# Two transformer layers on one core: from two program stages to one pipeline of sixteen samples

## The chip, the cores and the metric

The kernel runs on one core of a Trainium2 chip. The metric is the device time in microseconds (us) of one execution. A core has a TensorE for matmuls (PE in the profile, its weight loads PEld), VectorE (DVE), ScalarE (ACT), GpSimd (POOL) and SyncE (SP), which here only issues transfers. Each engine works through its own instructions in order, and they wait for each other by semaphores.

## The reference, cut to what matters

The input is 8 samples of 1024 tokens and 256 channels. A first block (layer norm with modulation, causal attention with 16 heads, gate) makes `x`. Then, with `h` the normalised and modulated `x`, two layers follow each other over all 8 samples, and a gate and a sum end it:

```python
def _layer(x, wqkv, qs, ksc, wo, lg, lb, w1, b1, w2, b2):
    h = shift_token(x)                     # half of the channels move on by a token
    q, k, v = split(h @ wqkv)              # 8 heads of 64
    q = l2norm(q) * qs
    k = l2norm(k) * ksc
    q, k = rotary_xpos(q, k)
    o = local_attention(q, k, v)           # windows of 128 tokens, this one and the one before
    x = x + o @ wo
    h = (shift_token(x) - mu) / sqrt(var + 1e-5) * lg + lb
    a, g = split(h @ w1 + b1)              # 682 channels each
    return x + (a * gelu(g)) @ w2 + b2
for l in range(2):
    x = _layer(x, wqkv[l], q_scale[l], ..., b2[l])
x = x_block1 + gb * x
```

Each layer has weights, scales and biases of its own. A sample's second layer needs only that sample's first.

## The kernel before, in words

`build` makes four stages by `stage`: the modulation, the first attention block (tiles `a_...`), and `layer_stage` twice (tiles `b_...`; the profile merges the names of the two layers). A stage is a `nc.Block` of its own: all engines enter it together and leave it together, and `clear` then resets the semaphores.

`layer_stage` is a software pipeline, laid out by `Frame`. Its unit of time is the step `g`, half a window of 128 tokens: 16 steps to a sample, 128 to the 8 samples (64 windows, 32 units of two windows). Every operation of window `w` has its step: q and k are projected at `2w-3` (`PROJECT_AT`), rotated and turned at `2w-2` (`ROTATE_AT`), v projected and scores made at `2w` and `2w+1`, the output projection follows at `2w+3` (`OUT_AT`). Every operation of unit `u` too: moments at `4u+6`, `hT` at `4u+7`, the first feed-forward product and the gelu at `4u+8` (`AG_AT`), the second product at `4u+10` (`W2_AT`), the sum and the store at `4u+11` (`ADD_AT`). Steps run from -4 to 135 in each layer. Each engine has a loop over `g` (`for g in frame.range`) with the same steps, and within a step the order is that of the code. The matmuls take float32 in parts (`three`, L1844): hi by hi, hi by lo, lo by hi, so every weight and activation is split into a hi part (ACT copies it) and a lo part (DVE subtracts).

What the change and the prediction touch:

- The start of each layer. SP issues all loads (L1501 to L1528): wqkv into the idle buffers `e` and `v`, w1 into `fr` and `ag`, wo into `qk`, w2 into `ag` and `hs`, the rotary tables `tab`, the small vectors, the first sample `fl`. ACT splits seven pieces (L1682), DVE makes their lo parts (L2014). Before the first projection is taken, ACT waits for all of them:

```python
if g == PROJECT_AT:
    act.wait_ge(lo_split, len(pieces))
    act.wait_ge(small_loaded, 16 * NSMALL)
```

- POOL multiplies the tables by the layer's scales (L1597, four multiplies), after which `rotation_products` (L2033 and L2037, DVE) can run. POOL then adds the two products (`add_turned`, L1609), scales k (`scale_k`, L1615), and multiplies the attention weights (`share_out`, L1624).
- DVE takes the row maxima of the scores (`row_tops`, L2064), ACT the exponentials (L1730). PE projects q (L1844, bank p), turns the rotated q and k (`turn_qk`, L1880), turns the weights (L1909).
- SP loads `fl` of the next sample, shifts rows into `hs` (`shift_rows`, L1534 and L1537) and stores a unit (L1555).

## Time and profile before

| what | value |
|---|---|
| median of 3 runs | 4214.67 us (4213.24 to 4216.29) |
| the profiled execution's own time | 4225.78 us |
| its span, first to last instruction | 4223.9 us |
| PE busy | 3783.4 us, 90% of the span |
| DVE, ACT, POOL busy | 73%, 62%, 45% |
| mean granted clock of PE | 0.954 |
| stage of the first layer | starts at 1474.16 us |
| stage of the second layer | starts at 2845.80 us |

[...] In the timeline a row is start, duration, engine, line, operation and tiles; in brackets stands the idle time of the engine before it, and what ended it.

### The profile page before, as it was taken

Reading aid. Unit: us, or ns where it says so; the run is one execution under the profiler, and the core shown is the slowest. Engines: PE = TensorE matmul, PEld = TensorE weight load, DVE = VectorE, ACT = ScalarE, POOL = GpSimd, SP = SyncE. Lnnn points to the kernel's source line nnn. Section 1 sums busy time; section 2 is a strip of 40 time slices with the busy share of each in tenths; the row PEclk is TensorE's granted clock in tenths of the full one; section 3 lists DMA queues with packets and bytes.
Section 4 is the critical chain, followed back from the end, with each engine's and each line's share of the span. In section 5 each row is a group of like instructions: output and inputs, shape, how many; then the busy total and the mean of one; then the engine's idle time right before and its main releaser. Section 6 shows DMA issues by size and latency. Waiting matters only on the chain. (4 is left out here: it accounts for less than half of the span.)

```text
span 4223.9 us, 88004 instructions
## 1 busy us (share of the span) xinstructions
PE 3783.4 (90%) x33070; PEld 2915.1 (69%) x33070; DVE 3073.9 (73%) x7221; ACT 2616.6 (62%) x5752; POOL 1883.9 (45%) x1453
## 2 busy tenths in 40 slices
PE   4899999999998569999999999976999999999997
PEld 2454544545444358888888888865888888888886
DVE  5577777777776367777877877736788788788884
ACT  1455555555554357777777777745777777777774
POOL 1212322322332135555555555533665656656664
PEclk7799999999998779999999999987999999999998
DMA  4334254244341110000000000001000000000000
GB/s 128 86 67 119 64 115 117 54 111 104 71 122 43 38 57 14 20 19 15 20 17 17 19 15 20 12 28 55 22 26 22 26 23 27 26 23 24 23 24 21
DMA packets 145443, 195.93 MB, mean 46 GB/s; under 512 B 21532, under 2 KB 119544, under 8 KB 145024
## 3 DMA queue, kind: packets, MB, share of 16 engines
q1 hardware_dynamic: 145024, 190.31, 17.6%
q8 instruction: 267, 4.37, 0.4%
q14 instruction: 152, 1.25, 0.1%
HBM read 113.66 MB, written 67.16 MB: 43 GB/s over the span
## 5 line engine op out<-in xcount | busy, mean ns | idle before, releaser
L728 ACT ACTIVATE a_e_t<-a_ring 128x1024 f32<-128x1024 f32 (+3 forms) x768 | 610.9, 809 | 530.3 <-PE a_ring L869 367.7
L1050 DVE TENSOR_REDUCE a_mx<-a_ring 128x2 f32<-128x1024 f32 (+3 forms) x768 | 724.6, 956 | 236.9 <-PE a_ring L869 118.7
L1624 POOL TENSOR_TENSOR b_e<-b_e,b_share 128x512 f32<-128x512 f32 (+1 forms) x512 | 503.9, 987 | 792.3 <-DVE b_share L2072 791.9
L1730 ACT ACTIVATE b_e<-b_e,b_bias 128x256 f32<-128x256 f32 (+1 forms) x1024 | 494.2, 486 | 155.2 <-DVE b_bias L2064 154.2
L2064 DVE CUSTOM_DVE_ANT_0 b_e<-b_bank_s,b_mask,b_inv 128x256 f32<-128x256 f32 (+1 forms) x1024 | 415.8, 460 | 42.3 <-PE b_bank_s L1898 42.3
L1609 POOL TENSOR_TENSOR b_qk_rot<-b_qk_rot,b_rot 128x512 f32<-128x512 f32 x256 | 350.1, 1377 | 142.5 <-DVE b_rot L2037 142.5
L1740 ACT ACTIVATE b_e_t<-b_bank_et 128x512 f32<-128x512 f32 (+1 forms) x512 | 287.3, 561 | 200.5 <-PE b_bank_et L1909 200.1
L882 PE MATMUL a_ring<-a_k_st,a_q_st 48*128 48x512 f32 (+3 forms) x1536 | 330.1, 427 | 78.3 <-ACT a_e_t L728 41.6
L907 PE MATMUL a_ring<-a_q_st,a_k_st 50*128 50x512 f32 (+3 forms) x1536 | 341.0, 442 | 35.9 <-ACT a_e_t L728 13.2
L907 PEld LDWEIGHTS a_ring<-a_q_st,a_k_st 50*128 50x128 f32 x1536 | 147.7, 189 | 296.3 <-issue 147.5
L1909 PE MATMUL b_bank_et<-b_ident,b_e 128*128 128x128 f32 x1920 | 311.4, 282 | 44.9 <-ACT b_e_t L1740 44.9
L924 PE MATMUL a_outp<-a_e_t,a_v_t 128*32 128x512 f32 (+3 forms) x3072 | 340.4, 516 | 12.4 <-ACT a_e_t L728 7.3
L1909 PEld LDWEIGHTS b_bank_et<-b_ident,b_e 128*128 128x128 f32 x1920 | 217.1, 141 | 141.0 <-issue 114.6
L1844 PE MATMUL b_bank_m<-b_h_t_hi,b_w_hi 128*128 128x256 f32 x1024 | 295.9, 289 | 18.9 <-DVE b_ag L2143 12.7
L1844 PE MATMUL b_bank_m<-b_h_t_hi,b_w_lo 128*128 128x256 f32 x1024 | 287.9, 281 | 0.0
L1844 PE MATMUL b_bank_m<-b_h_t_lo,b_w_hi 128*128 128x256 f32 x1024 | 287.8, 281 | 0.0
L2033 DVE TENSOR_TENSOR b_qk_rot<-b_qk,b_tab 128x512 f32<-128x512 f32 x256 | 264.1, 1032 | 26.1 <-ACT b_qk L1699 17.7
L1924 PE MATMUL b_bank_ot<-b_e_t,b_v 128*64 128x128 f32 x3840 | 282.0, 285 | 0.0
L1642 POOL TENSOR_TENSOR b_hid_lo<-b_ag,b_hid_hi 128x768 fp32r<-128x768 f32 x128 | 236.5, 1847 | 90.4 <-ACT b_hid_hi L1778 90.4
L1844 PE MATMUL b_bank_p<-b_wqkv_hi,b_turned_hi 128*128 128x512 f32 x512 | 227.9, 445 | 23.8 <-DVE b_turned_lo L2023 23.8
L882 PEld LDWEIGHTS a_ring<-a_k_st,a_q_st 48*128 48x128 f32 x1536 | 152.5, 195 | 131.5 <-ACT a_e_t L728 78.9
L1924 PEld LDWEIGHTS b_bank_ot<-b_e_t,b_v 128*64 128x64 f32 x3840 | 219.4, 138 | 33.4 <-issue 1.8
(237 smaller groups left out, 11057.5 us busy)
## 6 DMA issues: line engine op xcount, KB each, us to landing
a_q_st<-a_parts_q SPq DMA_DIRECT2D x192, 128.0 KB, 4.7
a_k_st<-a_parts_k SPq DMA_DIRECT2D x192, 128.0 KB, 7.4
a_parts_q<-a_qk_p SPq DMA_DIRECT2D x16, 1024.0 KB, 8.0
a_parts_k<-a_qk_p SPq DMA_DIRECT2D x16, 1024.0 KB, 8.2
b_fl<-f_rows SPq DMA_DIRECT2D x64, 256.0 KB, 4.1
a_xl<-in_L_attn_x SPq DMA_DIRECT2D x9, 1024.0 KB, 5.3
a_x<-in_L_attn_x SPq DMA_DIRECT2D x8, 1024.0 KB, 8.5
x_rows<-a_x SPq DMA_DIRECT2D x8, 1024.0 KB, 4.6
```

Of the source, the lines that this page charges most:

```text
L728: act.activation(e_t[:, step % 2, 2 * pair:2 * pair + 2, 0:cols], slot[:, :].rearrange("p (h t) -> p h t", h=2)[:, :, 0:cols], ACT.Exp).th ...
L882: mm = pe.matmul(slot[:, 512 * r:512 * r + cols], q_st[rows, 2 * g + pair, t * P:(t + 1) * P], k_st[rows, 2 * g + pair, 512 * piece:512 * ...
L907: mm = pe.matmul(slot[:, 512 * r:512 * r + cols], k_st[rows, 2 * g + pair, s * P:(s + 1) * P], q_st[rows, 2 * g + pair, lo:lo + cols], sta ...
L924: mm = pe.matmul(outp[32 * h:32 * h + VW, lo:512], v_t[:, s, 4 * g + h, :], e_t[:, (g * NSTEP + n) % 2, h, 0:512 - lo], start=(s == 0), st ...
L1050: dve.reduce_max(mx[:, g % 2, :, pair, piece, t:t + 1], slot[:, :].rearrange("p (r c) -> p r c", r=2)[:, :, 0:cols], AX.X)\
L1609: pool.tensor_tensor(qk_rot[:, a, :, :], qk_rot[:, a, :, :], rot[:, a, :, :], ALU.add)\
L1624: pool.tensor_tensor(weights, weights, share[:, h % SPS, 2 * j:2 * j + 2].unsqueeze(2) .broadcast_to([P, 2, 2 * WIN - lo]), ALU.mult).then ...
L1730: ins = act.activation(weights, weights, ACT.Exp, scale=-1.0, bias=bias[:, h % SPS, at:at + 1], accum_out=total[:, h % SPS, at:at + 1])
L1844: mm = pe.matmul(out, lhs(a), rhs(b), start=(first and j == 0), stop=(last and j == 2))
L1909: mm = pe.transpose(bank["et"][:, at:at + WIN], e[:, h % 2, j, hh, b * WIN:(b + 1) * WIN], ident[:, :])
L1924: mm = pe.matmul(bank["ot"][D2 * hh:D2 * (hh + 1), p * WIN:(p + 1) * WIN], v[:, u % 3, 2 * p + hh, :], e_t[:, j, 2 * hh + b, :], start=(b ...
L2064: dve.tensor_tensor_reduce(out=e[:, h % 2, j, hh, lo:], in0=bank[f"s{hh}"][:, 2 * WIN * j + lo:2 * WIN * (j + 1)], in1=mask[:, int(w % NWI ...
```

## The change

The two layers become one stage, `layers_stage`, over sixteen samples: `Frame` gets 128 windows and 64 units, and its steps run from -4 to 263. Step `128 + g` of it is the second layer's step `g`. `layer_stage` only collects the arguments and calls it once. The weights keep one set of hi and lo tiles, which the second layer's overwrite when the first layer's last use of them is over.

The weights come in 11 pieces (`PIECES`). Each has a step at which SP loads it and a step at which ACT and DVE split it, the same in both layers: `qk0` and `qk1` (the q and k columns of wqkv, 128x1024 each) -4 and -4; `v` (128x1024) -2 and -1; `wo` (128x1024) 2 and 3; four pieces of w1 (128x682 each) 4 and 5, 6 and 7, two at a time; w2 in three (768, 512 and 256 columns, the last on 42 partitions) 8 and 9. The raw data go through `qk`, `rot` and `sq`, which are idle between the sums of squares of a window and the next window's projections; the `square` and the rotation of the next window wait for the split. In odd steps the split stands ahead of the second exponentials on ACT and of the second `shares` on DVE, in even steps at the end of the step.

The second layer's tables are loaded into `tab` at step 124, after the first layer's last rotation, ahead of `qk0` and `qk1`, and POOL multiplies them at step 125, behind `share_out` and ahead of `add_turned`. Its `ln_g`, `ln_b`, `b1`, `b2` are loaded at step 133, each behind the first layer's last use. The waits for all pieces and all vectors at the start are gone; each consumer waits for its own piece. The padding of w1 and w2 is set to zero once, in the hi and lo tiles.

```diff
--- before.py
+++ after.py
@@ -1226,6 +1226,7 @@
...
         plain = lambda name: sems.enter_context(nc.semaphore(f"{pre}_{name}"))
-        frame = Frame(turns)
+        frame = Frame(turns * len(weights))
...
-        w1_raw = [x[:, 0:2 * HPAD].rearrange("p (a n) -> p a n", a=2) for x in (fr_flat, ag_flat)]
-        wqkv_raw = [flat(e[:, :, :, :, :], "g n h s")[:, 0:3 * INNER], flat(v[:, :, :, :], "w h d")]
-        wo_raw = flat(qk[:, :, :, :], "a h d").rearrange("p (k c) -> p k c", c=C)
-        w2_raw = ag_flat[:, 2 * HPAD:2 * HPAD + (HK - 1) * C].rearrange("p (k c) -> p k c", c=C)
-        w2_tail = flat(hs[:, 0:2, :], "t c")
-        pieces = [(wqkv_raw[n], wqkv_p[0][:, n, :], wqkv_p[1][:, n, :]) for n in range(CK)]
-        pieces += [(w1_raw[n], w1_p[0][:, n, :, :], w1_p[1][:, n, :, :]) for n in range(CK)]
-        pieces += [(w2_tail, w2_p[0][:, HK - 1, :], w2_p[1][:, HK - 1, :]),
-                   (wo_raw, wo_p[0][:, :, :], wo_p[1][:, :, :]),
-                   (w2_raw, w2_p[0][:, 0:HK - 1, :], w2_p[1][:, 0:HK - 1, :])]
...
+        qk_hi, qk_lo = (x[:, :, 0:2 * INNER] for x in wqkv_p)
+        v_hi, v_lo = (x[:, :, 2 * INNER:3 * INNER] for x in wqkv_p)
+        flat = lambda x, names: x.rearrange(f"p {names} -> p ({names})")
+        in_qk, in_rot = flat(qk[:, :, :, :], "a h d"), flat(rot[:, :, :, :], "a h d")
+        in_sq = flat(sq[:, :, :], "h d")
...
+        pieces = {}
+        pieces["qk0"] = (-4, -4, in_qk, qk_hi[:, 0, :], qk_lo[:, 0, :],
+                         lambda w: w["wqkv"][0:P, 0:2 * INNER])
+        pieces["qk1"] = (-4, -4, in_rot, qk_hi[:, 1, :], qk_lo[:, 1, :],
+                         lambda w: w["wqkv"][P:2 * P, 0:2 * INNER])
+        pieces["v"] = (-2, -1, part_of(in_sq, CK, INNER), v_hi, v_lo,
+                       lambda w: whole(w["wqkv"][:, 2 * INNER:3 * INNER]))
+        pieces["wo"] = (2, 3, part_of(in_sq, PAIRS, C), wo_p[0][:, :, :], wo_p[1][:, :, :], lambda w: whole(w["wo"]))
+        for n, at in ((0, 4), (1, 6)):
+            for a, raw in ((0, in_sq), (1, in_rot)):
+                pieces[f"w1{n}{a}"] = (at, at + 1, raw[:, 0:HID], w1_p[0][:, n, a, 0:HID], w1_p[1][:, n, a, 0:HID],
+                                       lambda w, n=n, a=a: w["w1"][n * P:(n + 1) * P, a * HID:(a + 1) * HID])
+        pieces["w2a"] = (8, 9, part_of(in_sq, 3, C), w2_p[0][:, 0:3, :], w2_p[1][:, 0:3, :],
+                         lambda w: whole(w["w2"][0:3 * P, :]))
...
+        def splits(g, which):
+
+            for layer in range(len(weights)):
+                for n, name in enumerate(order):
+                    if g == layer * turns * SPS + pieces[name][which]:
+                        yield layer, name, layer * len(order) + n
+
+        def weights_split(eng, name, w):
+
+            eng.wait_ge(lo_split, w // (turns * NWIN) * len(order) + order.index(name) + 1)
         def _(sp):
-            for n in range(CK):
-                sp.dma_start(wqkv_raw[n], wqkv[n * P:(n + 1) * P, :]).then_inc(raw_loaded[n], 16)
+            def load_pieces(g):
+                for layer, name, n in splits(g, 0):
+                    raw, w = pieces[name][2], layer * turns * NWIN
+                    if name == "qk0":
+                        reached(sp, turned_parts, 2 * w)
+                        reached(sp, squared, w)
+                    elif name == "qk1":
+                        reached(sp, summed_parts, 2 * w)
+                    elif name in ("v", "wo", "w100", "w110", "w2a"):
+                        sp.wait_ge(summed, (g - ROTATE_AT) // SPW + 1)
+                    else:
+                        sp.wait_ge(summed_parts, 2 * ((g - ROTATE_AT) // SPW + 1))
+                    sp.dma_start(raw, pieces[name][5](weights[layer])).then_inc(raw_loaded[name], 16)
...
+            def load_tables(layer):
+                sp.dma_start(qk_scale[:, 0, :], weights[layer]["q_scale"].partition_broadcast(P)).then_inc(tab_loaded, 16)
+                sp.dma_start(qk_scale[:, 1, :], weights[layer]["k_scale"].partition_broadcast(P)).then_inc(tab_loaded, 16)
+                for n in range(4):
+                    sp.dma_start(tab[:, n // 2, n % 2, :, :], tables[n].rearrange("(p w) d -> p w d", p=P))\
+                      .then_inc(tab_loaded, 16)
...
+            def next_layer(g):
+
+                for layer in range(1, len(weights)):
+                    at, u = g - layer * turns * SPS, layer * layer_units - 1
+                    if at == ROTATE_AT - 2:
+                        sp.wait_ge(turned_parts, 2 * layer * turns * NWIN)
+                        load_tables(layer)
+                    if at == NORM_AT - 2:
+                        taken(sp, ("hT", u))
+                        load_norm(layer)
+                        for m in range(HK):
+                            taken(sp, ("ag", u, m))
+                        reached(sp, b2_added, u + 1)
+                        load_bias(layer)
+
+            load_pieces(-4)
...
-            sp.wait_ge(stage_zero, 4)
-            for n in range(CK):
...
+            load_tables(0)
...
+            sp.wait_ge(const_made, n_const)
+            load_norm(0)
+            load_bias(0)
...
+                if w % UNIT == UNIT - 1 and i < turns * len(weights):
+                    reached(sp, f_stored[u % NU], i % turns + 1 if i >= turns else 0, 16)
...
+                next_layer(g)
+                if g > -4:
+                    load_pieces(g)
...
-            pool.wait_ge(tab_loaded, 16 * NTAB)
-            for a in range(2):
-                scales = qk_scale[:, a, :].rearrange("p (r d) -> p r d", r=2)
-                for r, view in ((0, scales), (1, scales[:, ::-1, :])):
-                    t = tab[:, a, r, :, :].rearrange("p w (r d) -> p w r d", r=2)
-                    pool.tensor_tensor(t, t, view.unsqueeze(1).broadcast_to([P, NWIN, 2, D2 // 2]), ALU.mult)\
-                        .then_inc(tab_made, 1)
...
+            def make_tables(layer):
+                pool.wait_ge(tab_loaded, 16 * NTAB * (layer + 1))
+                for a in range(2):
+                    scales = qk_scale[:, a, :].rearrange("p (r d) -> p r d", r=2)
+                    for r, view in ((0, scales), (1, scales[:, ::-1, :])):
+                        t = tab[:, a, r, :, :].rearrange("p w (r d) -> p w r d", r=2)
+                        pool.tensor_tensor(t, t, view.unsqueeze(1).broadcast_to([P, NWIN, 2, D2 // 2]), ALU.mult)\
+                            .then_inc(tab_made, 1)
...
+                    if w % (turns * NWIN) == 0:
+                        make_tables(w // (turns * NWIN))
                     add_turned(w)
...
-            for n, (raw, hi, lo) in enumerate(pieces):
-                act.wait_ge(raw_loaded[n], 16 * n_loads[n])
-                act.activation(hi, raw, ACT.Copy).then_inc(hi_split, 1)
+            def split_hi(layer, name, n):
+                act.wait_ge(raw_loaded[name], 16 * (layer + 1))
+                act.activation(pieces[name][3], pieces[name][2], ACT.Copy).then_inc(hi_split, 1)
+
...
-                if g == PROJECT_AT:
-                    act.wait_ge(lo_split, len(pieces))
-                    act.wait_ge(small_loaded, 16 * NSMALL)
...
+                if g % SPW:
+                    for layer, name, n in splits(g, 1):
+                        split_hi(layer, name, n)
...
-                    if w == 0:
-                        pe.wait_ge(lo_split, CK)
+                    if w % (turns * NWIN) == 0:
+                        weights_split(pe, "qk1", w)
...
-                        dve.wait_ge(const_made, n_const)
-                        dve.wait_ge(tab_made, 4)
-                        dve.wait_ge(small_loaded, 16 * NSMALL)
+                    if w % (turns * NWIN) == 0:
+                        dve.wait_ge(tab_made, 4 * (w // (turns * NWIN) + 1))
+                        weights_split(dve, "qk1", w)
+                    for layer, name, n in splits(g, 1):
+                        dve.wait_ge(lo_split, n + 1)
                     rotation_products(w)
+                if g % SPW == 0:
+                    for layer, name, n in splits(g, 1):
+                        split_lo(name, n)
+
...
+        layers_stage(nc, sems, pre, f_ins, f_outs, tables, all_weights, mod_dram, x1_dram, turns)
```

On SP, the start of the second layer was, before (the rows from the last store of the first layer on; `x2` and `x4` are repeated issues):

```order
L1555 DMA f_rows<-b_fr 128x2x256 x2
L1352 UNCONDITIONAL_BRANCH
L49 UNCONDITIONAL_BRANCH
L52 ISA x15
L48 UNCONDITIONAL_BRANCH
L1498 UNCONDITIONAL_BRANCH
L1501 DMA b_e<-in_L_ffn_wqkv 128x1536
L1501 DMA b_v<-in_L_ffn_wqkv 128x1536
L1503 DMA b_fl<-f_rows 128x2x256 x2
L1504 DMA b_qk_scale<-in_L_ffn_q_scale 128x64
L1505 DMA b_qk_scale<-in_L_ffn_k_scale 128x64
L1509 DMA b_fr<-in_L_ffn_w 128x682 x2
```

In the changed kernel the same loads stand in the running pipeline, here from step 124 (the first two rows are window 60's shift of rows) to step 127:

```order
L1590 DMA b_hs<-b_fr 127x128
L1593 DMA b_hs<-b_fr 1x16x8
L1540 DMA b_qk_scale<-in_L_ffn_q_scale 128x64
L1541 DMA b_qk_scale<-in_L_ffn_k_scale 128x64
L1543 DMA b_tab<-rotary_tables 128x512 x4
L1537 DMA b_qk<-in_L_ffn_wqkv 128x1024
L1537 DMA b_rot<-in_L_ffn_wqkv 128x1024
L1590 DMA b_hs<-b_fr 127x128
L1593 DMA b_hs<-b_fr 1x16x8
L1597 DMA b_fl<-f_rows 128x2x256
L1537 DMA b_sq<-in_L_ffn_wqkv 128x2x512
L1612 DMA f_rows<-b_fr 128x2x256
```

The end of the first stage and its branches are gone; the tables and two pieces of weights have moved between two shifts of rows.

On POOL, before, the second layer began with its constants and the tables, with nothing else to do:

```order
L1588 AFFINE_SELECT b_mask<-b_mask 128x256
L1597 TENSOR_TENSOR b_tab<-b_tab,b_qk_scale 128x512 x4
L1601 MEMSET b_hs 1x128
L1609 TENSOR_TENSOR b_qk_rot<-b_qk_rot,b_rot 128x512 x2
L1615 TENSOR_TENSOR b_qk_rot<-b_qk_rot,b_inv 128x512
```

Now the four table multiplies (L1660) stand in step 125, between `share_out` (L1682) and `add_turned` (L1667); the first row here ends step 124, the last row is step 126's `scale_k`:

```order
L1701 TENSOR_TENSOR b_hid_lo<-b_ag,b_hid_hi 128x768
L1682 TENSOR_TENSOR b_e<-b_e,b_share 128x512 x2
L1660 TENSOR_TENSOR b_tab<-b_tab,b_qk_scale 128x512 x4
L1667 TENSOR_TENSOR b_qk_rot<-b_qk_rot,b_rot 128x512 x2
L1701 TENSOR_TENSOR b_hid_lo<-b_ag,b_hid_hi 128x768
L1682 TENSOR_TENSOR b_e<-b_e,b_share 128x512 x2
L1673 TENSOR_TENSOR b_qk_rot<-b_qk_rot,b_inv 128x512
```

Everything in these rows but the tables stood in this order in every sample before.

## Rows read from the trace of the kernel before

**Rows 1.** Windows; columns are length, then busy (count) per engine, granted clock, DMA share, GB/s.

```profile
2600.00:2700.00 100.00, 96.66 (x823) 85.92 (x822) 79.08 (x219) 74.71 (x188) 54.33 (x45) 1.00 0.05 15
2780.00:2850.00 70.00, 44.21 (x327) 41.00 (x325) 18.59 (x60) 21.20 (x41) 17.42 (x21) 0.82 0.08 29
2850.00:2870.00 20.00, 5.06 (x15) 4.05 (x16) 11.28 (x9) 10.85 (x11) 5.10 (x5) 0.50 0.88 290
```

**Rows 2.** Timeline of SP: stores of units; before 2900 us first layer, then second.

```profile
1899.18 0.36 SPq L1555 DMA_DIRECT2D f_rows<-b_fr  x1
2543.73 0.37 SPq L1555 DMA_DIRECT2D f_rows<-b_fr  x1
...
3284.65 0.38 SPq L1555 DMA_DIRECT2D out<-b_fr  x1
3446.70 0.38 SPq L1555 DMA_DIRECT2D out<-b_fr  x1
3931.91 0.38 SPq L1555 DMA_DIRECT2D out<-b_fr  x1
```

**Rows 3.** Timeline, start of the first layer: PE, ACT, POOL, DVE.

```profile
1482.25 1.94 PE L1854 MATMUL b_bank_s<-b_ident,b_fl 128*128 128x128 f32 x8 [30.45 <-DMA b_fl<-f_rows]
1478.97 1.48 ACT L1682 ACTIVATE b_wqkv_hi<-b_e 128x1536 fp32r<-128x1536 f32 x1 [20.89 <-DMA b_e<-in_L_ffn_wqkv]
1496.46 0.77 PE L1844 MATMUL b_bank_p<-b_wqkv_hi,b_turned_hi 128*128 128x512 f32 x1 [12.27 <-DVE b_turned_lo L2023]
1494.37 4.97 POOL L1597 TENSOR_TENSOR b_tab<-b_tab,b_qk_scale 128x512 f32<-128x512 f32 x4 [16.99 <-DMA b_tab<-rotary_tables]
1500.21 0.69 DVE L2033 TENSOR_TENSOR b_qk_rot<-b_qk,b_tab 128x512 f32<-128x512 f32 x1 [3.90 <-ACT b_qk L1699]
```

**Rows 4.** Lines L1682 and L2014, the splits of 128x1024; durations are min/median/max.

```profile
L1682 ACT ACTIVATE b_wo_hi<-b_qk x2: 1039/1040/1040, 1490.0 to 2860.4; 128x1024 fp32r<-128x1024 f32 x2
L2014 DVE TENSOR_TENSOR b_wo_lo<-b_qk,b_wo_hi x2: 1216/1218/1219, 1491.8 to 2862.2; 128x1024 fp32r<-128x1024 f32 x2
```

**Rows 5.** DMA issues, start of the second layer; the last number is us to landing.

```profile
b_e<-in_L_ffn_wqkv SPq DMA_DIRECT2D x1, 768.0 KB, 4.1
b_tab<-rotary_tables SPq DMA_DIRECT2D x4, 256.0 KB, 7.8
```

**Rows 6.** Timeline of the first layer's steps 108 to 110: SP, DVE, ACT, PE, POOL.

```profile
2594.46 0.99 SPq L1537 DMA_DIRECT2D b_hs<-b_fr  x1
2606.17 0.48 DVE L2064 CUSTOM_DVE_ANT_0 b_e<-b_bank_s,b_mask,b_inv 128x256 f32<-128x256 f32 x1 [0.77 <-PE b_bank_s L1898]
2606.70 0.51 ACT L1730 ACTIVATE b_e<-b_e,b_bias 128x256 f32<-128x256 f32 x1
2607.55 0.48 PE L1844 MATMUL b_bank_p<-b_wqkv_hi,b_turned_hi 128*128 128x512 f32 x1
2610.17 1.04 POOL L1624 TENSOR_TENSOR b_e<-b_e,b_share 128x512 f32<-128x512 f32 x1 [0.49 <-DVE b_share L2072]
2610.51 1.24 DVE L2033 TENSOR_TENSOR b_qk_rot<-b_qk,b_tab 128x512 f32<-128x512 f32 x1
2614.57 0.47 DVE L2064 CUSTOM_DVE_ANT_0 b_e<-b_bank_s,b_mask,b_inv 128x256 f32<-128x256 f32 x1
2620.42 1.05 POOL L1615 TENSOR_TENSOR b_qk_rot<-b_qk_rot,b_inv 128x512 f32<-128x512 f32 x1 [0.38 <-DVE b_inv L2051]
2621.52 0.66 PE L1880 MATMUL b_bank_t<-b_ident,b_qk_rot 128*128 128x128 f32 x4
```

**Rows 7.** Timeline of PE in the first layer's filling, step 4.

```profile
1554.11 0.66 PE L1880 MATMUL b_bank_t<-b_ident,b_qk_rot 128*128 128x128 f32 x4 [2.66 <-POOL b_qk_rot L1615]
```

**Rows 8.** Line L2037, the second rotation product on DVE.

```profile
L2037 DVE TENSOR_TENSOR b_rot<-b_qk,b_tab x256: 676/679/1777, 1500.8 to 4127.0; 128x512 f32<-128x512 f32 x128
```

**Rows 9.** Timeline and windows of PE where it waits and its clock falls.

```profile
2785.49 0.63 PE L1909 MATMUL b_bank_et<-b_ident,b_e 128*128 128x128 f32 x4 [2.04 <-ACT b_e_t L1740]
2785.00:2790.00 5.00, 4.01 (x26) 0.73 0.00 0
```

More of the change, by code:

```diff
@@ L1228 @@
 PROJECT_AT, ROTATE_AT = -3, -2
+PIECES = ("qk0", "qk1", "v", "wo", "w100", "w101", "w110", "w111", "w2a", "w2b", "w2c")
 MOMENTS_AT, NORM_AT, AG_AT, W2_AT, ADD_AT = 6, 7, 8, 10, 11
@@ L1342, in step, with layers_stage @@
         self.eng.wait_ge(self.sem, self.n)
-def layer_stage(nc, sems, pre, f_in, f_out, tables, wqkv, qs, ks, wo, lg, lb, w1, b1, w2, b2, mod_dram, x1_dram, turns,
-                final):
+def layers_stage(nc, sems, pre, f_in, f_out, tables, weights, mod_dram, x1_dram, turns):
     with ExitStack() as ctx:
@@ L1420, in layer_stage @@
         stage_zero = plain("stage_zero")
-        raw_loaded = [plain(f"raw_loaded{n}") for n in range(7)]
+        raw_loaded = {name: plain(f"raw_loaded_{name}") for name in PIECES}
         hi_split = plain("hi_split")
         lo_split = plain("lo_split")
-        small_loaded = plain("small_loaded")
+        norm_loaded = plain("norm_loaded")
+        bias_loaded = plain("bias_loaded")
         tab_loaded = plain("tab_loaded")
@@ L1674, in _ @@
                 u = frame.unit(g, ADD_AT)
-                if u is not None and final:
+                if u is not None and u >= first_final:
                     finish(u)
@@ L1946, in first_products @@
             def first_products(u, m):
-                if u == 0 and m == 0:
-                    pe.wait_ge(lo_split, len(pieces))
+                if u % layer_units == 0 and m == 0:
+                    weights_split(pe, "w111", UNIT * u)
                 pe.wait_ge(h_lo, u + 1)
@@ L2179, in _ @@
                     values_lo(out)
+                if g % SPW:
+                    for layer, name, n in splits(g, 1):
+                        split_lo(name, n)
                 if h is not None:
```

138 lines of the change are left out of this document (79 added, 59 removed).

## The prediction

> **What bounds the kernel now.** I read the page's busy shares first, then the windows by stretch, then the timeline of SP for the pace, then the timelines of the engines around the two starts. In the middle of a layer PE is busy 96.66 of 100 us at a granted clock of 1.00, DVE 79.08, ACT 74.71 [rows 1]: PE's stream sets the pace, and the other engines matter where PE waits for them. Between the layers it is different: from 2780 to 2850 us PE is busy 44 of 70 us, from 2850 to 2870 us 5 of 20 us at clock 0.50 [rows 1]. This is the first layer's pipeline running empty, a stage's end, all loads and splits, and the second pipeline filling up. The change removes it. Steps say the same: 2 times 140 steps become 268.
>
> **What the removal is worth.** The stores of SP give it without a model of the drain. Units 7 and 23 of the first layer are four samples apart and 2543.73 - 1899.18 = 644.6 us: 161.1 us a sample. In the second layer 3931.91 - 3284.65 = 647.3 us, 161.8 us a sample [rows 2]. From unit 23 of the first layer to unit 11 of the second are 20 units, five samples, all in the full pipeline where there is no break: 2 x 161.1 + 3 x 161.8 = 807.6 us. They took 3446.70 - 2543.73 = 903.0 us [rows 2]. **Term A: -95.4 us**, if the joined pipeline ran at full pace across the border. It includes the branches, the semaphore clearing, the last store's landing and the slow clock. How far it does not run at full pace are terms D and E.
>
> **Term B, the start of the first layer.** Before, the first projection starts at 1496.46 us, behind all seven lo splits, though `fl` is turned from 1482.25 us on; the tables are loaded behind about 5.6 MB and are scaled from 1494.37 us for 4.97 us, and the first rotation starts at 1500.21 us [rows 3]. Now `qk0`, `qk1` (1.0 MB) and `fl` come first, then the tables. `fl` had 2.0 MB up to it and now 1.5, worth 1.4 us at about 0.35 MB a us (5.3 MB landed between the first piece at 1478.97 us and the tables at 1494.37 us [rows 3]). So: transposes at 1480.9, 1.9 us of them, 0.6 us for ACT's copy, then two hi splits of 1.04 us, the last lo split of 1.22 us [rows 4]: projection at about 1487.1 us. It takes 3.0 us at the low clock and its copy 0.6 us: rotation at 1490.7 us. The tables, with 2.5 MB up to them, land at about 1485 us and are scaled by 1490.5 us. Both chains agree: 9.5 us earlier. If the tables land as late after issue as before (7.8 us [rows 5]) it is 7 us; if DMA is faster, the projection's chain still holds it, at 11. **Term B: -9.5 us (-6 to -11).**
>
> **Term C, the other pieces in the first layer's filling.** Each odd step with pieces now has ACT's hi split ahead of the second exponentials and DVE's lo split behind it. By the 1.04 us and 1.22 us for 1024 columns [rows 4], a pair of w1 pieces (1364 columns) costs ACT 1.4 and DVE 1.7 us, w2 (1536) 1.6 and 2.0 us. While DVE makes the lo part of one, ACT makes the next, so what DVE's rotation is put back by is about one DVE sum less the time it idles there. In the filling, kT on PE waits for the chain rotation, `add_turned`, sums, `scale_k`: PE stood 2.66 us for it in step 4 [rows 7]. So a delay of the rotation there goes straight to PE. v: loaded when the first sums are done, lands in about 4 us (a 768 KB load took 4.1 [rows 5]), just before it is wanted: 0.3. wo: 0.9. First pair of w1, step 5: 1.4. Second pair, step 7, lies beside PE's long feed-forward step 8: 0.3. w2, step 9: 1.5. **Term C: +4.4 us.** Bounds: nothing if DVE's idle takes all of it, and 14 us (6312 columns serially on both engines).
>
> **Term D, the border itself, steps 124 to 126.** These are the steps 108 to 110 of the sample before, 16 steps earlier, so I lay the new work into their rows. At the end of step 108 ACT is free at 2606.7 [rows 6]; SP's queue is free behind the shift of rows at 2595.5 us [rows 6] and issues tables and both pieces (2.1 MB, eight issues, some 4 us), so they have landed by 2604 or 2605 us: no wait for DMA. Two hi splits end at 2608.7 us, the second lo split at 2610.1 us. `row_tops`, at 2606.17 before [rows 6], starts 3.9 us late; so do the exponentials, and `share_out`, whose second multiply stood at 2610.17 [rows 6], ends at 2615.1 us. Only then POOL scales the tables, for the 4.97 us of [rows 3], until 2620.1 us. DVE's rotation of the second layer's first window stood at 2610.51 [rows 6] and waits for them: 9.6 us late, and behind it on DVE wait the `row_tops` of step 110 (2614.57 before [rows 6]). PE meanwhile: q's projection (2607.55 before [rows 6]) waits 2.6 us for the lo split, the turned weights 3.2 us. In step 110 it has scores, values and v's projection, then waits 2.4 us for q's rotation, and some 2 us for `hid_lo`, which POOL makes behind the tables. Last, kT: POOL's `scale_k` ends at 2621.47 before and PE takes kT at 2621.52 [rows 6], without slack; it is now at 2630.7 us. PE cannot catch up, being the bound. **+9.3 us.** Bounds: 3.9 if the tables cost nothing more, some 18 if loads land late as well, as they would if each of them took the 7.8 us of [rows 5] behind the other.
>
> **Term E, the second layer's other pieces**, now in a full pipeline. In odd steps with `g` = 3 mod 4 the next step is PE's longest and covers them: v, wo, second w1 pair, 0.3 each. In those with 1 mod 4 kT follows without slack: w1's first pair 1.4, w2 1.9. **+4.2 us** (0 to 14). The seven small loads at step 133 take SP about 7.5 us in its queue. They can start when DVE is through step 132, as at 2606 us, and the next shift of rows follows the `row_tops` of step 134, as at 2616 us (2614.57 and four of them [rows 6]): nothing, and if that cover fails, up to 4 us, since the moments wait for `hs`.
>
> **Term F, the clock.** [...]
>
> The waits added to the steps (`bias_loaded`, `norm_loaded`, `f_stored`) are long fulfilled: nothing; their cover is the sample between load and use.
>
> **Sum:** -95.4 - 9.5 + 4.4 + 9.3 + 4.2 + 1.5 = -85.5 us against the profiled execution's own 4225.8 us: 4140 us there. That execution is 11.1 us above the median of the runs shown; against 4214.7 us the sum gives **4129 us**.
>
> [...] DVE's second product runs between 676 and 1777 ns for the same shape [rows 8], slow beside POOL. [...]
>
> **The rivals.**
> 1. *The border is nearly free.* If PE has more slack than I laid out, D shrinks to 3.9 and C and E to half: -95.4 - 9.5 + 2.2 + 3.9 + 2.1 = -96.7, 4118 us. For it: PE's rows of step 110 have work that does not hang on the rotation. Against: kT's lack of slack. Chance 0.17.
> 2. *Splits and border cost more.* Each of some 20 lo splits stretched by up to 1.1 us by POOL (1777 less 676 ns [rows 8]), of which half reaches PE, is +11; late loads at the border +6; clock +5: -63, 4151 us. Chance 0.18.
> 3. *The clock oscillates at the border and in the filling.* PE at 0.50 for a further 20 to 30 us costs 10 to 15 us: 4141 us. [...] Chance 0.08, and inside the range.
> 4. *Slower than before.* PE's clock in the second layer is full only because of the pause between the layers. Without it the clock is held below 1.00 in 1290 us of full pipeline. It decides from a loss of 85.5 us, 6.6% of that, a mean granted clock of about 0.93; at 0.90 the kernel takes some 4270 us. For it: only that the trace has no two layers without a pause. Against: the granted clock is 1.00 at 2600 to 2700 us, after more than a thousand us of full pipeline [rows 1]. Chance 0.02.
> 5. *The join does not happen*: some wait of the second layer's first sample for the first layer's last. The loads wait for that sample's own store, seven samples ago, and the weights for their last use. Then A is gone: 4210 us. Chance 0.01.
>
> **The numbers.** My forecast, 4129 with 4121 to 4139 as its own range, has 0.54. Rivals 1 to 3 are all on the same side. The range from 4111 to 4153 us takes in the bounds of B to F short of all being bad at once, and holds about 0.85. A measurement of this kernel tells some 0.2%, 8 us, from no change. Faster 0.96, within it 0.01, slower 0.03.
>
> **What would show it.** In the changed profile: the stores of the first layer's unit 23 and the second's unit 11 lie 807.6 + 15 = 823 us apart (806 to 812: rival 1; over 830: rival 2). The first rotation comes about 9.5 us earlier after the stage's start. At the border DVE stands some 5 us before the first rotation, released by POOL's tables, and PE before kT. The pace away from the border stays 161.1 and 161.8 us a sample; a second layer slower than 162.5 us would make the forecast wrong by rival 4, and DMA as the releaser of the splits at step 124 would make term D wrong.

## The result and the profile after

The changed kernel takes 4151.4 us (median of 4, 4146.5 to 4158.4), the one before 4214.0 in the same rounds: ratio 0.9856, 95% interval 0.9834 to 0.9878. In a second set of rounds the ratio was 0.9841 (0.9822 to 0.9859), 67 us less. It is faster, and the forecast, 85.5 us less, was too good by 19 to 25 us: 4151.4 us lies outside the forecast's own range (4121 to 4139 us), though inside the wide one (4111 to 4153 us). (One execution of the run without the small loads, below, had a granted clock of 0.82 and is left out.)

The page of the changed kernel, its head and first part:

```profile
span 4154.3 us, 88049 instructions
PE 3759.8 (91%) x33070; PEld 2895.4 (70%) x33070; DVE 3079.0 (74%) x7229; ACT 2612.0 (63%) x5759; POOL 1887.2 (45%) x1444
```

The spans of the two profiled executions differ by 4223.9 - 4154.3 = 69.6 us. The stores on SP that answer to [rows 2], units 23, 31, 32 (the second layer's 0) and 43 (its 11):

```profile
2538.94 0.37 SPq L1612 DMA_DIRECT2D f_rows<-b_fr  x1
...
2875.07 0.38 SPq L1612 DMA_DIRECT2D f_rows<-b_fr  x1
...
2932.26 0.39 SPq L1612 DMA_DIRECT2D out<-b_fr  x1
...
3376.98 0.38 SPq L1612 DMA_DIRECT2D out<-b_fr  x1
```

Units 23 and 43 are 838.0 us apart. The forecast had 823, and "over 830" was to be rival 2. Taken so, the border costs 30 us where 15 were expected, and the worst place is between units 31 and 32, 57.2 us instead of 40.8. But PE has hardly a wait there. The windows of the changed kernel (columns as in [rows 1]):

```profile
2741.00:2791.00 50.00, 41.77 (x341) 36.38 (x340) 34.64 (x93) 32.16 (x77) 27.41 (x22) 0.97 0.20 68
...
2832.00:2875.00 43.00, 39.79 (x340) 34.94 (x339) 35.21 (x92) 32.42 (x78) 22.91 (x18) 1.00 0.19 52
2875.00:2932.00 57.00, 51.98 (x435) 45.43 (x434) 47.32 (x126) 42.68 (x108) 31.60 (x25) 1.00 0.08 25
2932.00:2973.00 41.00, 39.96 (x342) 35.37 (x341) 33.23 (x92) 30.83 (x77) 24.92 (x21) 1.00 0.08 24
```

The 57 us hold 435 matmuls, and a unit has 340: more work lies between these two stores, and only a few us more of waiting (at the last row's pace 435 matmuls take some 52 us). So a store is no fixed point of the pipeline. The timelines of DVE (`add_unit`), POOL (`finish`) and SP show why, first the kernel before, at unit 23 and at the second layer's unit 11:

```profile
2543.02 0.69 DVE L2154 TENSOR_TENSOR b_fr<-b_bank_m,b_fr 128x512 f32<-128x512 f32 x1
...
3432.40 0.68 DVE L2154 TENSOR_TENSOR b_fr<-b_bank_m,b_fr 128x512 f32<-128x512 f32 x1
3444.01 1.30 POOL L1650 TENSOR_TENSOR b_fr<-b_fr,b_gate_r 128x512 f32<-128x512 f32 x1
3445.38 1.29 POOL L1652 TENSOR_TENSOR b_fr<-b_fr,b_x_l 128x512 f32<-128x512 f32 x1
```

then the changed one:

```profile
2538.23 0.68 DVE L2234 TENSOR_TENSOR b_fr<-b_bank_m,b_fr 128x512 f32<-128x512 f32 x1
...
3362.68 0.68 DVE L2234 TENSOR_TENSOR b_fr<-b_bank_m,b_fr 128x512 f32<-128x512 f32 x1
3374.29 1.30 POOL L1710 TENSOR_TENSOR b_fr<-b_fr,b_gate_r 128x512 f32<-128x512 f32 x1
3375.66 1.29 POOL L1712 TENSOR_TENSOR b_fr<-b_fr,b_x_l 128x512 f32<-128x512 f32 x1
```

The first layer's store follows `add_unit` by 0.71 us (2543.73 in [rows 2]), the second's by 14.30 (3446.70), since `finish` comes last in POOL's step and the store behind it. From one layer to the other, 13.6 us of that lag are in the distance of the stores, in both kernels. Between the two `add_unit` there are 3432.40 - 2543.02 = 889.4 us before and 3362.68 - 2538.23 = 824.5 us after. All distances below are between `add_unit` rows on DVE.

### The profile page after: what moved, and what is told of

It reads as the page before. It is cut to its first block, busy times and chain, and to the rows that moved or that the text cites. A ratio compares the mean times of both kernels' runs of the same rounds, so it can differ in the third digit from the quotient of the medians.

```text
span 4154.3 us, 88049 instructions
## 1 busy us (share of the span) xinstructions
PE 3759.8 (91%) x33070; PEld 2895.4 (70%) x33070; DVE 3079.0 (74%) x7229; ACT 2612.0 (63%) x5759; POOL 1887.2 (45%) x1444
## 4 chain that ended last, share of the span: by engine, by line
PE 24%; DVE 14%; ACT 12%; DMA 8%; issue 5%; POOL 0%; DVEq 0%; SPq 0%; POOLq 0%; ACTq 0%
PE b_bank_m L1914 10%; DMA b_hs<-b_fr 8%; PE b_bank_p L1914 5%; ACT b_e L1794 4%; DVE b_e L2142 3%; PE b_bank_et L1979 2%; PE b_bank_t L1914 2%; DVE b_qk_rot L2111 2%; ACT L1837 2%; DVE b_rot L2115 2%; PE b_bank_ot L1994 2%; PE b_bank_s L1968 1%; ACT b_e_t L1804 1%; DVE b_ag L2206 1%; ACT b_ag L1829 1%
## 5 line engine op out<-in xcount | busy, mean ns | idle before, releaser
L1682 POOL TENSOR_TENSOR b_e<-b_e,b_share 128x512 f32<-128x512 f32 (+1 forms) x512 | 505.9, 991 | 801.2 <-DVE b_share L2150 801.1
L1667 POOL TENSOR_TENSOR b_qk_rot<-b_qk_rot,b_rot 128x512 f32<-128x512 f32 x256 | 351.7, 1384 | 130.1 <-DVE b_rot L2115 130.1
L907 PE MATMUL a_ring<-a_q_st,a_k_st 50*128 50x512 f32 (+3 forms) x1536 | 340.0, 441 | 40.7 <-ACT a_e_t L728 13.7
L2115 DVE TENSOR_TENSOR b_rot<-b_qk,b_tab 128x512 f32<-128x512 f32 x256 | 247.8, 968 | 0.0
```

The costliest lines, as they stand in the source:

```text
L907: mm = pe.matmul(slot[:, 512 * r:512 * r + cols], k_st[rows, 2 * g + pair, s * P:(s + 1) * P], q_st[rows, 2 * g + pair, lo:lo + cols], sta ...
L1667: pool.tensor_tensor(qk_rot[:, a, :, :], qk_rot[:, a, :, :], rot[:, a, :, :], ALU.add)\
L1682: pool.tensor_tensor(weights, weights, share[:, h % SPS, 2 * j:2 * j + 2].unsqueeze(2) .broadcast_to([P, 2, 2 * WIN - lo]), ALU.mult).then ...
```

## The experiments

"Stage start" is the issue of the stage's first load on SP (1474.16 us before, 1471.47 after). The whole time scatters with the stages ahead of it, which no run edits: in the traces below the stage starts anywhere from 1454.45 to 1474.97 us. Distances inside the stage repeat much better, and the verdicts rest on them. The times are medians; "no small loads" has its time from the first of its two runs (three executions) and its distances from the trace of the second, a single execution of 4160.6 us. In us, worked out from the rows of each trace:

| kernel | start to unit 7 | unit 28 to 29 | 29 to 30 | 30 to 31 | 31 to 32 | unit 23 to 43 | time |
|---|---|---|---|---|---|---|---|
| before | 424.3 | | | | | 889.4 | 4214.0 |
| changed | 422.5 | 50.1 | 40.7 | 43.4 | 43.6 | 824.5 | 4151.4 |
| changed, again | 421.2 | 50.1 | 40.8 | 43.5 | 43.8 | 824.4 | 4151.8 |
| bare border | 421.8 | 40.8 | 38.9 | 40.8 | 40.8 | 808.3 | 4137.3 |
| no reload | 421.6 | 46.0 | 38.9 | 40.8 | 40.8 | 813.4 | 4139.8 |
| no small loads | 421.7 | 50.0 | 40.7 | 43.4 | 43.7 | 825.3 | 4144.5 |
| tables early | 422.6 | 46.2 | 40.6 | 43.4 | 43.8 | 821.0 | 4148.5 |
| tops first | 423.6 | 45.4 | 40.8 | 43.6 | 43.8 | 820.7 | 4147.8 |
| three early | 421.5 | 46.3 | 40.8 | 43.4 | 43.8 | 821.3 | 4144.2 |
| border tuned | 423.2 | 46.2 | 40.6 | 43.5 | 43.8 | 821.0 | 4148.7 |
| fill spread | 418.6 | 46.2 | 40.7 | 43.5 | 43.6 | 821.1 | 4143.0 |
| lo on POOL | 429.0 | 46.0 | 42.9 | 47.0 | 48.2 | 830.6 | 4166.6 |
| both moves | 430.2 | 45.4 | 42.8 | 47.5 | 48.2 | 830.2 | 4166.6 |

### What a border without anything for the second layer costs

```diff
-            for layer in range(len(weights)):
+            for layer in range(1):
                 for n, name in enumerate(order):
...
-                    if w % (turns * NWIN) == 0:
-                        make_tables(w // (turns * NWIN))
+                    if w == 0:
+                        make_tables(0)
```

`next_layer` is empty too, and the waits count one layer's loads.

> Leaves out all that is loaded, split or scaled for the second layer (pieces, tables, small loads), so that it computes with the first layer's weights and tables: the seamless border. Theory 1: 17 us less than the changed kernel, about 4135 us; w2 of unit 23 to w2 of unit 43 on PE takes 808 us, while the stores of the same units lie 821 us apart, since the second layer's store lies behind POOL's finish and the first's does not. Theory 2 (term A of the forecast was right at -95.4 us): 30 us less, about 4121 us, and 808 us between the stores.

DVE's `add_unit` of units 23 and 43 in the bare border:

```profile
2538.16 0.68 DVE L2225 TENSOR_TENSOR b_fr<-b_bank_m,b_fr 128x512 f32<-128x512 f32 x1
...
3346.44 0.68 DVE L2225 TENSOR_TENSOR b_fr<-b_bank_m,b_fr 128x512 f32<-128x512 f32 x1
```

808.3 us, against the 807.6 that the forecast took for a seamless border. The stores of the same trace, 2538.87 and 3360.75, are 821.9 apart, as theory 1 had it: it holds. The median time, 4137.3 us, is 14 us under the changed kernel's, where theory 1 had 17 and theory 2 had 30. So the changed kernel loses 824.5 - 808.3 = 16.2 us at its border, and the removal is worth 889.4 - 808.3 = 81.1 us.

### The border's loss taken apart

Only the first edit of the one above, with tables and small loads kept:

> Leaves out the loads and splits of all the second layer's weight pieces, so that it computes with the first layer's weights; tables and small loads stay. Theory 1 (stores of the two layers lie at different distances behind PE's w2, so the 30 us between stores overstate the border; on PE it costs 17): the splits are 4 us of the border's steps 124 to 126 and 8 us of the steps behind it, so the time falls by 10 to 12 us, and the stores of units 31 and 32 still lie over 50 us apart. Theory 2 (the 30 us are a real loss, made by splits that POOL's products stretch, my rival 2): the time falls by 20 to 25 us and those stores come to about 41 us apart.

813.4, and the stores of units 31 and 32 are still 54.4 us apart: the pieces cost 11.1 us and the tables the other 5.1. Of the pieces' 11.1, 4.1 are between units 28 and 29 and 1.8, 2.6 and 2.8 in the next three. Theory 1. The time fell by about 12 us.

The NORM branch of `next_layer` left out; then once more:

> Leaves out the seven small loads of the second layer at step 133 (ln_g, ln_b, b1, b2), which then uses the first layer's. Theory 1 (they are covered, as the forecast took them): within 1 us of the changed kernel, the stores of units 31 and 32 still 57 us apart. Theory 2 (4-byte elements hold up the DMA queues behind which the shift of rows stands): the time falls by 4 to 16 us and the stores' distance with it.

> The same kernel as in the run without the seven small loads, for a trace at full clock. Theory 1 (covered): w2 of unit 23 to w2 of unit 43 takes 824 us as in the changed kernel, within 1 us. Theory 2 (they cost): 808 to 820 us.

825.3 and the same steps as in the changed kernel: the small loads are covered.

### The tables' place on POOL

```diff
+                w = frame.window(g, PROJECT_AT)
+                if w is not None and w % (turns * NWIN) == 0:
+                    make_tables(w // (turns * NWIN))
                 if frame.half(g) is not None:
...
-                    if w % (turns * NWIN) == 0:
-                        make_tables(w // (turns * NWIN))
                     add_turned(w)
```

> Edit: at step 125 POOL scales the second layer's tables ahead of share_out instead of behind it; POOL stands 8.39 us there in the changed kernel. Theory 1 (the border costs 17 us on PE, 9 of them at steps 124 to 126, and of those 5 are the tables' place in POOL's queue): the rotation's wait of 5.70 us for the tables is gone or under 1 us, w2 of unit 28 to w2 of unit 29 falls from 49.8 to about 44.8 us, the time falls by 5 us. Theory 2 (the tables land late or the splits set the wait anyway): the wait for the tables turns into one for DMA or for PE's projection, and the time falls by under 2 us.

The changed kernel at step 125, timelines of DVE, PE and POOL:

```profile
2763.95 1.22 DVE L2091 TENSOR_TENSOR b_wqkv_lo<-b_qk,b_wqkv_hi 128x1024 fp32r<-128x1024 f32 x1 [2.30 <-ACT b_wqkv_hi L1744]
...
2766.37 0.50 PE L1914 MATMUL b_bank_p<-b_wqkv_hi,b_turned_hi 128*128 128x512 f32 x1 [2.60 <-DVE b_wqkv_lo L2091]
...
2771.07 5.02 POOL L1660 TENSOR_TENSOR b_tab<-b_tab,b_qk_scale 128x512 f32<-128x512 f32 x4
...
2776.11 0.69 DVE L2111 TENSOR_TENSOR b_qk_rot<-b_qk,b_tab 128x512 f32<-128x512 f32 x1 [5.70 <-POOL b_tab L1660]
...
2779.18 1.12 PE L1950 MATMUL b_bank_t<-b_ident,b_qk_rot 128*128 128x128 f32 x4 [2.88 <-POOL b_qk_rot L1667]
```

and with the tables early:

```profile
2744.43 4.98 POOL L1660 TENSOR_TENSOR b_tab<-b_tab,b_qk_scale 128x512 f32<-128x512 f32 x4
...
2748.13 2.35 DVE L2092 TENSOR_TENSOR b_wqkv_lo<-b_qk,b_wqkv_hi 128x1024 fp32r<-128x1024 f32 x1 [2.30 <-ACT b_wqkv_hi L1745]
2750.41 1.21 DVE L2092 TENSOR_TENSOR b_wqkv_lo<-b_rot,b_wqkv_hi 128x1024 fp32r<-128x1024 f32 x1
...
2751.67 0.50 PE L1915 MATMUL b_bank_p<-b_wqkv_hi,b_turned_hi 128*128 128x512 f32 x1 [3.72 <-DVE b_wqkv_lo L2092]
```

The wait of 5.70 us is gone, but 3.5 us came of it instead of 5. The first lo split now runs beside the last table product and takes 2.35 us instead of 1.22: it starts at 2748.13 us, the product ends at 2749.41, and the split ends 1.07 us after that. PE waits 3.72 instead of 2.60. To test that:

```diff
+                    make_tables(w // (turns * NWIN), (0, 1, 2))
...
+                        make_tables(w // (turns * NWIN), (3,))
                     add_turned(w)
```

> Edit: three of the four table products ahead of share_out at step 125, the fourth behind it. Theory 1 (with all four ahead, the last runs beside DVE's first lo split and stretches it from 1.22 to 2.35 us, and PE waits 3.72 us instead of 2.60): the split takes about 1.2 us again, PE waits 2.6 us, and w2 of unit 28 to unit 29 falls from 46.7 to about 45.3 us, 1.1 to 1.5 us less. Theory 2 (the stretch has another cause, such as the load that lands then): split and wait as with all four ahead.

```profile
2763.47 3.75 POOL L1662 TENSOR_TENSOR b_tab<-b_tab,b_qk_scale 128x512 f32<-128x512 f32 x3
...
2767.18 1.22 DVE L2096 TENSOR_TENSOR b_wqkv_lo<-b_qk,b_wqkv_hi 128x1024 fp32r<-128x1024 f32 x1 [2.30 <-ACT b_wqkv_hi L1749]
...
2769.60 0.50 PE L1919 MATMUL b_bank_p<-b_wqkv_hi,b_turned_hi 128*128 128x512 f32 x1 [2.60 <-DVE b_wqkv_lo L2096]
...
2774.30 1.29 POOL L1662 TENSOR_TENSOR b_tab<-b_tab,b_qk_scale 128x512 f32<-128x512 f32 x1
...
2775.62 0.69 DVE L2116 TENSOR_TENSOR b_qk_rot<-b_qk,b_tab 128x512 f32<-128x512 f32 x1 [1.97 <-POOL b_tab L1662]
```

(POOL, DVE and PE with three early.) The cause of the stretch is shown: 1.22 and 2.60 again. But the border does not get shorter, 821.3 against 821.0: the expected 1.1 us were not there. The last two rows show where they went. The fourth product, now behind `share_out`, makes DVE's rotation wait 1.97 us, and with all four early the rotation waited for no table. PE's projection comes 1.1 us earlier, and the rotation behind it does not.

Two other orders of the same steps. The first keeps all four tables early and makes the lo splits right behind `row_tops`:

```diff
                 if h is not None:
                     row_tops(h)
+                if (g - 1) % SPW == 0:
+                    for layer, name, n in splits(g - 1, 1):
+                        split_lo(name, n)
...
-                if g % SPW == 0:
-                    for layer, name, n in splits(g, 1):
-                        split_lo(name, n)
```

> Edit: tables ahead of share_out as in the run before, and on DVE row_tops of the step 125 ahead of the two lo splits, in the 2.30 us in which DVE waits for ACT's hi split. Theory 1 (the remaining 5.9 us of the steps 124 to 126 are row_tops, exponentials and kT behind the splits): w2 of unit 28 to unit 29 falls from 46.7 to about 45 us, that is 2 us less. Theory 2 (PE's wait of 2.60 us for the lo splits is what remains, and the splits now come 0.5 to 2 us later): it rises to 47 or 48 us.

Unit 29 comes 0.8 us earlier, and the whole border is 0.3 us shorter, within the scatter. PE's wait for the split stays 3.73. Neither theory's number came. The splits wait for ACT's hi split in either order, so moving `row_tops` does not change PE's wait for them.

The second starts from three early:

```diff
-                    if at == ROTATE_AT - 2:
+                    if at == ROTATE_AT - 3:
                         sp.wait_ge(turned_parts, 2 * layer * turns * NWIN)
...
+                if g % SPW == 0:
+                    for layer, name, n in splits(g, 1):
+                        split_hi(layer, name, n)
                 if w is not None:
                     key_hi(w)
```

> Edit: as the run before; tables and qk pieces loaded at the end of step 123 (tables) and 124, ahead of the shift of rows, and ACT's hi splits of the even step ahead of key_hi. Theory 1 (PE's remaining 2.6 us are ACT's table load and key_hi ahead of the hi splits): PE waits under 1.5 us for the lo splits, unit 28 to unit 29 takes about 43.5 us, and unit 23 to 43 some 817.5 us. Theory 2 (key_hi is late then, and the next scores wait for it, or the pieces land later than ACT is free): no gain against the run before.

PE waits 2.51 us, not under 1.5. ACT's hi split starts right behind its table load, about 0.5 us earlier in the step than with three early, but DVE's first lo split then runs beside POOL's third table product and takes 1.62 us instead of 1.22. The timelines of ACT and DVE:

```profile
2765.36 1.28 ACT L1842 ACT_TABLE_LOAD   x1
...
2766.66 1.06 ACT L1749 ACTIVATE b_wqkv_hi<-b_qk 128x1024 fp32r<-128x1024 f32 x1
...
2767.75 1.62 DVE L2096 TENSOR_TENSOR b_wqkv_lo<-b_qk,b_wqkv_hi 128x1024 fp32r<-128x1024 f32 x1 [1.82 <-ACT b_wqkv_hi L1749]
```

No gain, and the rotation waits for the fourth product here too (1.98 us). Theory 2's result, though not by key_hi.

### The lo splits on another engine

```diff
+                    if j == 0 and g % SPW:
+                        for layer, name, n in splits(g, 1):
+                            pool.wait_ge(hi_split, n + 1)
+                            pool.wait_ge(lo_split, n)
+                            raw, hi, lo = pieces[name][2:5]
+                            pool.tensor_tensor(lo, raw, hi.bitcast(F32), ALU.subtract).then_inc(lo_split, 1)
...
-                if g % SPW:
-                    for layer, name, n in splits(g, 1):
-                        split_lo(name, n)
```

The tables are early here too.

> Edit: tables ahead of share_out, and the lo splits of the odd steps (v, wo, w1, w2, both layers) on POOL behind its first share_out instead of on DVE. POOL stands 4 to 8 us in each of these steps. Theory 1 (terms C and E are DVE's chain to the rotation and kT): the steps behind the border, 7 us over the bare border, fall by 3 to 4 us, and of the 5.4 us lost in the first layer's filling 2 to 3 us come back. Theory 2 (the second share_out and add_turned now stand behind 2 to 3 us of splits, which stretch DVE's products as well): no gain, or up to 5 us more in each place.

> Edit: tables ahead of share_out, row_tops ahead of the even step's lo splits, odd steps' lo splits on POOL. Theory 1: the sum of the two runs before, 6 to 8 us less than with the tables alone from first projection to unit 43. Theory 2: no less than with the tables alone.

9.6 us more at the border than with the tables early alone, and 6.4 in the filling; both moves together, nearly the same (9.2 and 7.6). POOL, step 133, w1's first pair, and DVE's rotation behind it:

```profile
2862.03 1.66 POOL L1726 TENSOR_TENSOR b_w_lo<-b_sq,b_w_hi 128x682 fp32r<-128x682 f32 x1
2863.84 1.67 POOL L1726 TENSOR_TENSOR b_w_lo<-b_rot,b_w_hi 128x682 fp32r<-128x682 f32 x1
...
2865.59 1.46 DVE L2118 TENSOR_TENSOR b_qk_rot<-b_qk,b_tab 128x512 f32<-128x512 f32 x1 [1.40 <-POOL b_w_lo L1726]
```

DVE makes the same in 0.87 and 0.86 us. Now DVE's rotation waits for `rot`, and POOL's second share_out and `add_turned` stand behind both. POOL is busy 45% of the span, but its idle time is not there. Theory 2.

### The first layer's filling

The edits of border tuned, and:

```diff
+        early = {"v": (-2, part_of(in_e[0], CK, INNER)), "wo": (0, part_of(in_e[1], PAIRS, C))}
+        for n in range(2):
+            for a in range(2):
+                k = 2 * n + a
+                early[f"w1{n}{a}"] = (2 + 2 * n, in_ag[:, k * HID:(k + 1) * HID])
...
```

> Edit: as the run before; besides, v, wo and w1 of the first layer are loaded at its start into e and ag, which nothing uses yet, and split at the ends of steps -2, 0, 2 and 4, where DVE waits 2.2 to 3.3 us for key_hi or scores. Theory 1 (the 5.4 us lost in the filling are splits in odd steps ahead of the rotation): 3 to 5 us less from the stage's start to w2 of unit 7 (419.0 in the changed kernel), the time 8 to 12 us under the changed kernel's. Theory 2 (in the even steps they push row_tops and key_lo out, and PE's scores with them, or the 2.6 MB ahead of the small loads delay something): no less, or up to 3 us more.

Start to unit 7 takes 418.6 us, where the nine traces with the changed kernel's own filling (rows 2 to 10 of the table) have 421.2 to 423.6. Not all of that is the edit's. The first projection comes 12.9 us after the stage's start here and 13.2 to 15.8 us in the nine; from it to unit 7 this kernel takes 405.7 us and they take 406.4 to 408.6. So the spreading is worth 0.7 to 2.9 us, under theory 1's 3 to 5. With 3.4 us less at the border this is the shortest stage of all that compute the whole reference. Its time, 4143.0 us, ratio to before 0.9818 (0.9797 to 0.9840), cannot be told from the changed kernel's.

### How far the distances scatter

> The changed kernel once more, unedited, for how far a trace's distances and the times scatter. Theory 1 (the times scatter by the stages ahead, the distances inside the joined stage do not): first load of the stage to w2 of unit 43 on PE within 1.5 us of 1887.7 us, 67 us less than before the change, while the start of the stage moves by 5 to 20 us between executions; the ratio comes out between 0.982 and 0.986. Theory 2 (the 67 us are in part chance): the distance is off by 3 us or more.

Stage start 1472.95 us. Stage start to `add_unit` of unit 43 takes 1890.5 us and in the first trace 1891.2, before the change 1958.2: 67 us less, and the ratio, 0.9841, says 67 too. (The 1887.7 of the expectation is the same to PE's last w2 row.)

## Why the prediction was wrong where it was

**Term A, -95.4: measured -81.1.** This is the step that failed: "From unit 23 of the first layer to unit 11 of the second ... They took 3446.70 - 2543.73 = 903.0 us [rows 2]", set against 807.6 us from distances inside one layer. A store of the first layer and one of the second are different events: the second stands 14.3 us behind `add_unit`, the first 0.7. The 13.6 us between them are no part of the drain, and the join can't remove them. With the lag taken off the two stores, which were in the trace, A is 807.6 - 889.4 = -81.8, the sum -71.9 and the time 4143 us. The 807.6 itself was right to 0.7 us.

**Term B, -9.5: measured -7.2.** The first projection stood 22.30 us behind the stage start [rows 3] and now 15.11. `fl` was turned 8.1 us after the start in both kernels (1482.25 in [rows 3], 1479.55 now), where "`fl` had 2.0 MB up to it and now 1.5, worth 1.4 us" had it earlier. That part is scatter as much as error: in the nine traces of the changed filling it comes 6.8 to 8.8 us after the start (forecast 6.7), and the term lies between -6.5 and -9.1. And the second lo split took 2.28 us, as POOL scaled the tables beside it, which took 6.73 us instead of 4.97. DVE and POOL of the changed kernel:

```profile
1483.10 1.23 DVE L2091 TENSOR_TENSOR b_wqkv_lo<-b_qk,b_wqkv_hi 128x1024 fp32r<-128x1024 f32 x1 [0.18 <-ACT b_wqkv_hi L1744]
1484.24 2.28 DVE L2091 TENSOR_TENSOR b_wqkv_lo<-b_rot,b_wqkv_hi 128x1024 fp32r<-128x1024 f32 x1
...
1483.41 6.73 POOL L1660 TENSOR_TENSOR b_tab<-b_tab,b_qk_scale 128x512 f32<-128x512 f32 x4 [7.86 <-DMA b_tab<-rotary_tables]
```

In the bare border's trace POOL's first product starts 0.03 us behind the second split instead of 0.83 us ahead of it. There the split keeps its length, and the four table products take 6.03 us:

```profile
1483.29 1.22 DVE L2082 TENSOR_TENSOR b_wqkv_lo<-b_rot,b_wqkv_hi 128x1024 fp32r<-128x1024 f32 x1
...
1483.32 6.03 POOL L1651 TENSOR_TENSOR b_tab<-b_tab,b_qk_scale 128x512 f32<-128x512 f32 x4 [7.90 <-DMA b_tab<-rotary_tables]
```

So in these two traces the instruction that started second was the longer one, by about 1.1 us: the split 2.28 us for 1.22, the four products 6.03 for 4.97. From `fl` to the first projection it is 7.03 us with a stretched split and 5.97 with an unstretched one.

**Term C, +4.4: measured +5.4.** From the first projection to `add_unit` of unit 7: 402.0 us before, 407.4 after (406.4 to 408.6 in the nine traces, so +4.4 to +6.6). That splits in the odd steps cost it is shown in part: spreading them gave back 0.7 to 2.9 us. Where the rest goes is open.

**Term D, +9.3: measured +9.3** (unit 28 to 29, 50.1 for 40.8). Step by step too: forecast were a wait of 2.6 us at q's projection, tables of 4.97 us behind share_out, a wait of some 5 us at the rotation; the rows above have 2.60, 5.02 and 5.70. PE's wait for q's rotation, forecast at 2.4 us, is the 2.88 us above; before kT it waits only 0.30 us. No split at the border was released by a DMA.

**Term E with F, +5.7: measured +6.9** (16.2 less 9.3). Small loads nothing, as forecast. The pieces cost 1.8 us in the unit with v (forecast 0.3), 2.6 in the one with wo and the first pair of w1 (1.7) and 2.8 in the one with the second pair and w2 (2.2): all were too cheap, v above all. No run shows F's 1.5 us; what the traces show is the granted clock in windows of 5 us. Before the change one had 0.73 behind a wait of PE of 2.04 us [rows 9]. In the changed kernel the granted clock fell in two windows, behind the waits of 5.70 us on DVE and 2.88 on PE; at the earlier wait of 2.60 us it stayed at 1.00:

```profile
2765.00:2770.00 5.00, 3.20 (x15) 2.43 (x16) 4.47 (x15) 3.25 (x11) 1.04 (x1) 1.00 0.00 0
...
2775.00:2780.00 5.00, 2.12 (x13) 1.70 (x11) 3.88 (x5) 0.11 (x1) 2.97 (x3) 0.90 0.00 2
2780.00:2785.00 5.00, 4.35 (x29) 4.06 (x28) 4.25 (x14) 4.10 (x14) 4.82 (x4) 0.75 0.13 22
```

This is 5 x 0.10 + 5 x 0.25, at most 1.8 us. The second trace of the same kernel has a wait of 2.59 us at the same place, and there the clock did fall, and once more behind waits of 1.87 and 1.97 us:

```profile
2765.00:2770.00 5.00, 2.55 (x8) 1.76 (x9) 4.73 (x13) 3.12 (x9) 0.23 (x1) 0.83 0.00 0
2770.00:2775.00 5.00, 5.00 (x38) 4.32 (x38) 1.22 (x4) 4.15 (x9) 4.67 (x5) 0.83 0.01 3
...
2785.00:2790.00 5.00, 5.00 (x37) 4.83 (x35) 2.47 (x12) 1.92 (x7) 2.08 (x2) 0.66 0.51 166
```

That is 5 x (0.17 + 0.17 + 0.34) = 3.4 us by the same sum, and the trace without the small loads has 5.1. Yet unit 28 to 29 takes 50.1, 50.1 and 50.0 us in the three, and unit 23 to 43 takes 824.5, 824.4 and 825.3. So F, forecast at 1.5, is under 1 us. In the first trace, with the low clock between them, the wait behind the 2.88 us is 0.65 us, and in the second trace, at full clock, it is 1.97 us: part of the lost clock lies where PE would wait anyway. The windows behind have 1.00 again, so rival 3 is not what happened. A dip did not come with every wait of PE: the rows show one in one trace (0.90 and 0.75) and two in the other (0.83 over two windows, then 0.66).

**The sum:** -81.1 - 7.2 + 5.4 + 16.2 = -66.7 us, against 67.0 between the two traces inside the stage. The other 2.7 us of the 69.6 between the spans are the stage's earlier start, which the change does not touch.

**The rivals.** Rival 2 had the measured time, 4151 us, but not its cause. Its stretch of lo splits by POOL is real: 2.28 and 2.35 us in place of 1.22. Both are where tables run beside a split, though; of the changed kernel's other border splits (1.22 for 1024 columns, 0.86 for 682) none is stretched, and POOL was idle beside all of them, but for 0.03 us. So there was little for rival 2 to stretch. The stretch is not the splits' alone. Two lines of DVE that run beside POOL's `add_turned` in the changed kernel, durations in ns as min/median/max:

```profile
L2115 DVE TENSOR_TENSOR b_rot<-b_qk,b_tab x256: 676/679/1792, 1490.9 to 4058.7; 128x512 f32<-128x512 f32 x128
L2142 DVE CUSTOM_DVE_ANT_0 b_e<-b_bank_s,b_mask,b_inv x1024: 334/475/489, 1506.0 to 4091.4; 128x256 f32<-128x256 f32 x149, 128x128 f32<-128x128 f32 x22
```

The rotation product reads two tiles in SBUF and is stretched to 1.79 us (the one at 2777.93 us takes 1.75, beside an `add_turned` from 2777.49 to 2779.13); `row_tops` reads its scores from a PSUM bank and never takes over 0.49 us (0.47 at 2780.00 us, beside the next `add_turned`, 2779.76 to 2781.04). Rival 4: the second layer's pace from unit 39 to 55 is 648.3 us for four samples, 162.1 a sample (161.8 before), below the 162.5 that would have spoken for it. Rival 1 had the border nearly free; it costs 16 us. Rival 5: PE has no pause between the layers; its longest wait at the border is the 2.88 us above.
